# Start-up work of an attention and look-up FFN kernel in another order, and rounding by an integer write

## The chip, the cores and the metric

The kernel runs on one core of a Trainium2 chip. A core has five instruction streams: TensorE (PE, matrix products), VectorE (DVE), ScalarE (ACT), GpSimd (POOL) and SyncE (SP, which here only issues transfers). Each works through its own list in order and waits on semaphores. Transfers (DMA) run on 16 engines and are issued from the SP and ACT lists. The metric is the device time of one execution in microseconds. The kernel before took 281.17 us, the median of three runs (278.72 to 283.21).

## What is computed

1024 rows of 256 channels go through a gated cross attention over 1024 context rows, and then through a gated FFN whose weights are given as indices into a table of 16 entries.

```
q = (layernorm(x) @ Wq + bq) * 0.25;  k, v = ctx @ Wkv + bkv         # 16 heads of 16 channels
fq(x, axis): s = max(max|x| over axis / 127, 1e-8);  clip(round(x / s), -127, 127) * s
q = fq(q, per row and head);  k = fq(k, per row and head);  v = fq(v, per channel, over all rows)
attn = softmax(q @ k.T);  attn = round(attn / (max / 255)) * (max / 255)
x = x + tanh(g_xattn) * ((attn @ v) @ Wp + bp)
gate = y @ lut[gate_idx].T;  up = y @ lut[up_idx].T                  # y = layernorm(x), 688 channels
x = x + tanh(g_ffn) * ((silu(gate) * up) @ lut[down_idx].T)
```

## The kernel before

The attention is worked off in 128 **units**, unit u being head `u % 16` of the row tile `u // 16` (8 tiles of 128 rows). For a unit PE makes 128x1024 scores (L1105), DVE takes their minimum for the bias of the exponential (`max_unit`, L893), ACT takes the exponential (`exp_unit`, L720), SP issues a transposing DMA for every two units (`transpose_probs`, L396, 512 KB), and PE multiplies by v six units later (L1139). Every engine has a function `beside(u)` that puts other work behind unit u, so the lists of the engines are written by hand from tables of unit numbers.

**Decoding the FFN weights** is such other work. The three index matrices (0 gate, 1 up, 2 down) are each loaded as 32-bit integers (688 KB), converted to 16 bits on ACT (`indices_to_16_bits`, L656), written to DRAM by SP (`keep_indices`, L409, 344 KB), and read back four times over by SP, in two or three chunks (`spread_indices`, L417). DVE compares a chunk with the entry numbers and so writes one-hot **marks**: there are nine **blocks** b0 to b8 (three per matrix), each made by four compares (`mark_places`, L882), and two mark buffers, so that block b needs block b-2 decoded. PE multiplies the marks by **pickers**, a small table of the entries split in three 16-bit parts (`make_pickers`, L828 to L834, once), in 30 **pieces** (`decode_weights`, L1214; three pieces per block for gate and up, four for down). ACT copies each piece's sums from PSUM (`store_parts`, L729), and POOL adds the three parts (`add_parts`, L554 and L556). Block b0 is marked ahead of unit 0; piece i from 3 on has its marks at unit i - 2. A piece is decoded at the unit after its block is marked at the earliest, one a unit: pieces 0 to 2 at units 1 to 3, the last (29) at unit 31. Until then the scores have two PSUM buffers, since the third, S[2], is the decode's; from unit `TRIPLE` = 34 on they have three.

**Ahead of unit 0** the keys are made in four blocks of 256 rows: PE projects, DVE finds the largest value, scales, divides and rounds (`quantise_keys`: the last instruction, L847, adds and subtracts 1.5 * 2**23), POOL multiplies by the scale (`scale_keys`, L502), ACT writes the upper fp16 part twice (`first_part`, L674), DVE the rest (`second_part`, L853), POOL copies that (`repeat_lower_part`, L508), and SP transposes (L376). The queries of tile 0 take a like way over POOL (`quantise_q`, four steps) and SP (L388). v is projected transposed, its largest values are taken on DVE (L866), and POOL rounds it with two instructions per half (`integers_of_v`, L512 and L514). Tile 0 is normalised first: DVE gives a first guess of 1/std (`guess_rstd`, L807 to L814), POOL improves it (`invert_std`, L474 to L480) and ACT applies it. Sums and squares of the other tiles are taken on ACT (L702, L707). `SPREADS`, `KEEPS`, `TO_16_BITS`, `X_UNITS` and `query_unit` say at which unit a step stands.

## Time and profile before

| | |
|---|---|
| median of 3 runs | 281.17 us |
| the profiled execution's own time | 280.28 us |
| its span in the trace | 278.4 us |
| busy: PE, DVE, ACT, POOL | 237.8, 235.1, 213.2, 161.7 us |
| granted PE clock, mean | 0.945 of full speed |
| first unit on DVE | at 37.63 us |
| unit 32 on DVE | at 110.63 us |
| end of the last exponentials and the tail | from about 250 us |

A unit takes about 2.3 us between 37.63 and 110.63 us (32 units in 73.0 us) and about 1.46 us after that. To read the rows: the first number is the start in us from the span's start, the second the busy time; a bracket says how long the engine had been idle before and who released it ("[1.43 <-DMA ...]"). "x4" is a run of four instructions merged. `<-` in a name is output from input.

### The profile page before, as it was taken

Reading aid. Unit: us, or ns where it says so; the run is one execution under the profiler, and the core shown is the slowest. Engines: PE = TensorE matmul, PEld = TensorE weight load, DVE = VectorE, ACT = ScalarE, POOL = GpSimd, SP = SyncE. Lnnn points to the kernel's source line nnn. Section 1 sums busy time; section 2 is a strip of 40 time slices with the busy share of each in tenths; the row PEclk is TensorE's granted clock in tenths of the full one; section 3 lists DMA queues with packets and bytes.
Section 4 is the critical chain, followed back from the end, with each engine's and each line's share of the span. In section 5 each row is a group of like instructions: output and inputs, shape, how many; then the busy total and the mean of one; then the engine's idle time right before and its main releaser. Section 6 shows DMA issues by size and latency. Waiting matters only on the chain.

```text
span 278.4 us, 7164 instructions
## 1 busy us (share of the span) xinstructions
PE 237.8 (85%) x2662; PEld 172.0 (62%) x2662; DVE 235.1 (84%) x462; ACT 213.2 (77%) x417; POOL 161.7 (58%) x292
## 2 busy tenths in 40 slices
PE   7999036957886989799998899999999999989996
PEld 7753015645664766576576567567656766659885
DVE  3696988879999999788998999899899989994514
ACT  0454946878976788889899879979989999994423
POOL 1458594868879754884673485377457533543430
PEclk9999757899888699899999999999999999999999
DMA  7649999899998997989999999999999999996001
GB/s 247 202 177 209 209 312 257 122 256 212 239 182 200 163 141 154 161 134 239 182 198 196 231 195 169 266 180 219 210 209 209 198 236 202 203 171 137 10 2 38
DMA packets 164501, 52.03 MB, mean 187 GB/s; under 512 B 159346, under 2 KB 162548, under 8 KB 164340
## 3 DMA queue, kind: packets, MB, share of 16 engines
q1 hardware_dynamic: 161888, 49.49, 93.5%
q10 hardware_dynamic: 2580, 2.10, 2.3%
q8 instruction: 21, 0.34, 0.5%
q14 instruction: 12, 0.10, 0.1%
HBM read 9.63 MB, written 2.11 MB: 42 GB/s over the span
## 4 chain that ended last, share of the span: by engine, by line
PE 25%; ACT 24%; issue 11%; DVE 4%; POOL 2%; DMA 2%; DVEq 0%; ACTq 0%
ACT work L720 10%; ACT spread L720 9%; PE B L1189 7%; PE A L1139 4%; PE S L1105 3%; ACT vT L755 3%; PE S L1177 3%; DVE ctxT_sb L893 3%; DMA ctxT_sb<-work 2%; PE B L1177 2%; PE A L1145 1%; DVE marks L882 1%; PE A L1250 1%; PE B L1168 1%; PE S L1189 1%
## 5 line engine op out<-in xcount | busy, mean ns | idle before, releaser
L893 DVE TENSOR_SCALAR_CACHE_REDUCE ctxT_sb<-S 128x1024 f16<-128x1024 f32 x128 | 152.8, 1218 | 10.8 <-PE S L1105 10.4
L720 ACT ACTIVATE work<-S,ebias 128x1024 uint16<-128x1024 f32 x80 | 88.9, 1113 | 19.3 <-DVE ctxT_sb L893 19.2
L1105 PE MATMUL S<-keysT,qT 64*128 64x512 f16 x256 | 51.6, 404 | 26.3 <-ACT work L720 12.8
L720 ACT ACTIVATE spread<-S,ebias 128x1024 uint16<-128x1024 f32 x48 | 53.1, 1112 | 3.5 <-DVE ctxT_sb L893 3.2
L1105 PEld LDWEIGHTS S<-keysT,qT 64*128 64x128 f16 x256 | 12.2, 93 | 45.6 <-ACT work L720 18.9
L578 POOL TENSOR_TENSOR vT<-vT 128x256 f32<-128x256 f32 x21 | 15.3, 728 | 41.9 <-ACT vT L755 41.9
L882 DVE TENSOR_SCALAR marks<-spread,group_sb 128x1792 bf16<-128x1792 bf16 (+3 forms) x36 | 30.8, 872 | 4.2 <-DMA spread<-idx_dram 2.8
L1214 PE MATMUL S<-pickers,marks 128*128 128x96 bf16 (+1 forms) x536 | 32.7, 224 | 0.1
L1214 PEld LDWEIGHTS S<-pickers,marks 128*128 128x128 bf16 (+1 forms) x536 | 28.8, 109 | 3.9 <-issue 3.5
L1177 PE MATMUL B<-yT,wg 128*128 128x128 f32 x144 | 25.7, 302 | 0.8
L554 POOL TENSOR_TENSOR parts<-parts 128x160 f32<-128x160 f32 (+2 forms) x30 | 17.4, 579 | 13.8 <-ACT parts L729 13.6
L1177 PE MATMUL B<-yT,wu 128*128 128x128 f32 x144 | 22.6, 281 | 0.0
L1177 PEld LDWEIGHTS B<-yT,wg 128*128 128x128 f32 x144 | 19.3, 194 | 5.4 <-ACT yT L742 2.6
L1177 PEld LDWEIGHTS B<-yT,wu 128*128 128x128 f32 x144 | 19.6, 198 | 0.0
L1139 PEld LDWEIGHTS A<-vint,spread 128*128 128x128 f16 x384 | 13.0, 96 | 9.2 <-issue 7.9
L1189 PE MATMUL B<-wd,vT 128*128 128x256 f32 x72 | 18.4, 392 | 0.0
L565 POOL TENSOR_SCALAR nt<-rs,half 128x1 f32<-128x1 f32 x21 | 7.2, 343 | 18.2 <-DVE rs L930 16.8
L1139 PE MATMUL A<-vint,spread 128*128 128x16 f16 x384 | 16.1, 170 | 1.0 <-ACT qz L685 0.7
L582 POOL TENSOR_TENSOR vT<-vT 128x256 f32<-128x256 f32 x21 | 15.3, 731 | 1.8
L720 ACT ACTIVATION_READ_ACCUMULATOR work<-S,ebias 128x1 f32 x80 | 15.8, 198 | 0.0
L729 ACT COPY parts<-S 128x480 f32<-128x480 f32 (+2 forms) x30 | 15.3, 509 | 0.4 <-POOL wg L556 0.4
L1189 PEld LDWEIGHTS B<-wd,vT 128*128 128x128 f32 x72 | 12.7, 190 | 1.2
(178 smaller groups left out, 443.7 us busy)
## 6 DMA issues: line engine op xcount, KB each, us to landing
idx_dram<-idx SPq DMA_DIRECT2D x3, 344.0 KB, 6.6
ctxT_sb<-ctxT SPq DMA_DIRECT2D x2, 512.0 KB, 3.7
spread<-idx_dram SPq DMA_DIRECT2D x1, 1024.0 KB, 6.2
out<-x_sb SPq DMA_DIRECT2D x8, 128.0 KB, 2.0
spread<-idx_dram SPq DMA_DIRECT2D x2, 480.0 KB, 4.7
x_sb<-x ACTq DMA_DIRECT2D x1, 896.0 KB, 14.2
spread<-idx_dram SPq DMA_DIRECT2D x2, 448.0 KB, 5.4
spread<-idx_dram SPq DMA_DIRECT2D x1, 896.0 KB, 7.1
```

The costliest lines, as they stand in the source:

```text
L554: pool.tensor_tensor(part(0), part(0), part(1), ALU.add).then_inc(s["sum_step"], 1)
L578: pool.tensor_tensor(gu[:, 1, :], gu[:, 0, :], gu[:, 1, :], ALU.mult).then_inc(s["gated_ready"], 1)
L582: pool.tensor_tensor(h, h, gu[:, 1, :], ALU.mult).then_inc(s["h_ready"], 1)
L720: nc.scalar.activation(probs[pair_buffer(p)][:, j, :], score_buffer(u)[:, :], ACT.Exp, bias=ebias[u % 3][:, :], scale=-1.0, accum_out=psum ...
L729: nc.scalar.copy(parts[i % 2][0:rows, :, 0:cols], decode_bank(i)[0:rows, 0:3 * PARTS].rearrange("p (e c) -> p e c", e=3)[:, :, 0:cols]).th ...
L882: last = nc.vector.tensor_scalar(hot[b % HOTS][v][:, 0:width], spread[m % 2][:, first:first + width], group_sb[:, v:v + 1], None, ALU.is_e ...
L893: nc.vector.tensor_scalar(junk[:, u % 2, :], score_buffer(u)[:, :], math.log(PMAX), None, ALU.add, ALU.min, accum_out=ebias[u % 3][:, :]). ...
L1105: last = nc.tensor.matmul(score_buffer(u)[:, c * HALF:(c + 1) * HALF], qT[t % 2][c * R:(c + 1) * R, h, :], keysT[c * R:(c + 1) * R, h, :], ...
L1139: last = nc.tensor.matmul(O[:, h * D:(h + 1) * D], probsT[pair_buffer(p)][:, j, i, :].bitcast(fp16), vint[:, i, h * D:(h + 1) * D], start= ...
L1177: last = nc.tensor.matmul(bank[:, half, (c - a) * P:(c - a + 1) * P], w[:, k, c * P:(c + 1) * P], yT[:, k, :], start=(k == 0), stop=(k == ...
L1189: last = nc.tensor.matmul(down_bank(p), h[:, c * P:(c + 1) * P], wd[:, c, :], start=(c == 0), stop=(c == FCH - 1))
L1214: last = nc.tensor.matmul(target, hot[block % HOTS][v][:, first + g * rows:first + (g + 1) * rows], pickers[:, v, :, :], start=(v == 0), s ...
```

## The change

Two things are done. **Rounding:** keys are multiplied by the inverse scale straight into a 16-bit integer tile (the write rounds), and ACT converts that to fp32; v is likewise written as 16-bit integers, now by DVE, and POOL only converts them to fp16. **Order:** the load of `entry` goes from fifth to third place, the load of x tiles 1 to 7 from ACT's list to SP's, the second index matrix is loaded, converted, kept and partly spread before unit 0, the pickers are made right behind the biases, b0 and also b1 are marked ahead of unit 0, and pieces 0 to 2 are decoded there. One step of the queries of tile 0 goes from POOL to ACT. The scaling of `bp` and `Wp` and one clearing go from ahead of the units to units 5, 8 and 11.

```diff
-    SPREADS = {3: (1, 0), 6: (1, 1), 10: (2, 0), 16: (2, 1)}
+    SPREADS = {5: (1, 1), 9: (2, 0), 15: (2, 1)}
-    AHEAD = len(of_block(0))
+    EARLY = len(of_block(0))
+    AHEAD = EARLY + len(of_block(1))
-    UNIT_OF = {**{i: 0 for i in range(AHEAD)}, **{i: u for u, i in PIECE_AT.items()}}
+    UNIT_OF = {**{i: -1 for i in range(AHEAD)}, **{i: u for u, i in PIECE_AT.items()}}
-    DECODE_AT = {}
+    DECODE_AT = {i - EARLY: i for i in range(EARLY)}
+        BIAS_UNIT, PROJECTION_UNIT, CLEAR_UNIT = 5, 8, 11
-        X_UNITS = {3: 1, 7: 2, 11: 3, 14: 4}
-        TO_16_BITS = {0: 1, 2: 2}
+        X_UNITS = {4: 1, 7: 2, 11: 3, 14: 4}
+        TO_16_BITS = {5: 2}
-            return 4 if n == 1 else (n - 2) * H + 12
+            return 5 if n == 1 else (n - 2) * H + 12
-        KEEPS = {1: 1, 4: 2}
+        KEEPS = {6: 2}
...
 SP
             keep_indices(0)
+            load_indices(1)
             spread_indices(0, 0)
-            for b in range(KB):
-                transpose_keys(b)
+            sp.dma_start(x_sb[:, 1:NT, :], x...)
+            transpose_keys(0)
+            spread_indices(0, 1)
+            transpose_keys(1)
+            transpose_keys(2)
             transpose_q(0)
-            for m in range(1, MATS):
-                sp.dma_start(idx_sb[m], idx[m, :, :])
-            spread_indices(0, 1)
-            for m in V_ORDER:
-                transpose_v(m)
+            transpose_keys(3)
+            keep_indices(1)
             spread_indices(0, 2)
+            transpose_v(V_ORDER[0])
+            spread_indices(1, 0)
+            transpose_v(V_ORDER[1])
+            load_indices(2)
...
 POOL
             def integers_of_v(m):
-                pool.wait_ge(s["v_step"], 4)
-                pool.tensor_scalar(vT[:, m, :], vT[:, m, :], vinv[:, m:m + 1], ROUND, ALU.mult, ALU.add)
-                pool.tensor_scalar(vTint[:, m, :], vT[:, m, :], -ROUND, 1.0, ALU.add, ALU.mult)
+                pool.tensor_scalar(vTint[:, m, :], vTint[:, m, :].bitcast(i16), 1.0, 0.0, ALU.mult, ALU.add)
...
-            quantise_q(0, 2)
+            quantise_q(0, 3)
             repeat_lower_part(3)
-            quantise_q(0, 3)
+            clear_weights(0)
+            clear_weights(1)
             means()
+            add_parts(0)
             for m in V_ORDER:
                 integers_of_v(m)
             variances()
-            ... (the scaling of bp_sb and wp_sb)
+            add_parts(1)
             invert_std(1, 1, NT)
-            clear_weights()
...
 ACT
+            def integers_of_keys(b):
+                act.wait_ge(s["krounded"], b + 1)
+                nc.scalar.copy(kint[:, b, :], kint16[:, b, :])
+            def upper_part_of_q():
+                nc.scalar.copy(qparts[:, :, :, 0, :], heads(qq[:, :])...)
             indices_to_16_bits(0)
+            integers_of_keys(0)
             norm_x([0])
+            integers_of_keys(1)
             first_part(0)
             store_xnT(0)
+            integers_of_keys(2)
             first_part(1)
             store_qz(0)
             first_part(2)
+            integers_of_keys(3)
+            indices_to_16_bits(1)
+            upper_part_of_q()
             first_part(3)
...
+            store_parts(0)
             ... (the squares of tiles 1 to 7)
+            store_parts(1)
...
 DVE
-                chain(nc.vector.tensor_tensor(heads(kint[:, b, :]), heads(bank), wide(kinv[:, :], 2 * H), ALU.mult), "k_step", n + 4)
-                nc.vector.tensor_scalar(kint[:, b, :], kint[:, b, :], ROUND, ROUND, ALU.add, ALU.subtract)
+                nc.vector.tensor_tensor(heads(kint16[:, b, :]), heads(bank), wide(kinv[:, :], 2 * H), ALU.mult)
+            def round_v():
+                for m in V_ORDER:
+                    nc.vector.tensor_scalar(vTint[:, m, :].bitcast(i16), vT[:, m, :], vinv[:, m:m + 1], None, ALU.mult)
...
             split_biases()
+            make_pickers()
             dve.wait_ge(s["in_x0"], 16)
             guess_rstd()
...
             second_part(2)
+            mark_places(0, range(VP // 2, VP), False)
             second_part(3)
-            make_pickers()
+            dve.wait_ge(s["kq_ready"], KB)
+            mark_places(0, range(VP // 2), True)
             largest_v(0)
             largest_v(1)
             scale_v()
+            round_v()
-            dve.wait_ge(s["kq_ready"], KB)
-            mark_places(0, range(VP))
+            mark_places(1, range(VP), True)
...
 PE
+            for i in range(EARLY):
+                decode_weights(i)
             for u in range(NU):
```

By these tables piece i from 6 on has its marks at unit i - 5, pieces 3 to 5 are decoded at units 0 to 2, the last piece at unit 28, and `TRIPLE` is 32.

**Place 1: DVE behind the biases.** In the lists below `vT` holds the biases at first, `ident` is the identity and `stats`, `mv`, `var`, `bits`, `rstd` are the steps of `guess_rstd`. Before:

```order
L823 CAST bias_parts<-vT 1x512
L807 BN_STATS stats<-x_sb 128x6
L808 BN_AGGR mv<-stats 128x2
L809 TENSOR_SCALAR var<-mv 128x1
L813 TENSOR_SCALAR bits<-var 128x1
L814 TENSOR_SCALAR rstd<-bits 128x1
L843 TENSOR_REDUCE kmax<-A 128x32
```

And now:

```order
L862 CAST bias_parts<-vT 1x512
L867 TENSOR_REDUCE same_row<-ident 128x32
L868 CAST entry_hi<-entry 128x4
L869 TENSOR_TENSOR entry_rest<-entry,entry_hi 128x4
L870 CAST entry_hi<-entry_rest 128x4
L871 TENSOR_TENSOR entry_rest<-entry_rest,entry_hi 128x4
L872 CAST entry_hi<-entry_rest 128x4
L873 TENSOR_TENSOR pickers<-same_row,entry_hi 128x384
L846 BN_STATS stats<-x_sb 128x6
L847 BN_AGGR mv<-stats 128x2
```

The seven instructions of the pickers now stand ahead of the guess of 1/std and so of the whole key chain.

**Place 2: DVE ahead of unit 0.** `spread` are the indices, `marks` the marks, `ctxT_sb` is here only the place where the instruction of a unit puts a result that nobody reads. Before:

```order
L834 TENSOR_TENSOR pickers<-same_row,entry_hi 128x384
L866 TENSOR_REDUCE vmax<-vT 128x1 x2
L870 TENSOR_SCALAR vscale<-vmax 128x2
L871 RECIPROCAL vinv<-vscale 128x2
L1003 TENSOR_SCALAR tg2h<-tg 128x1
L882 TENSOR_SCALAR marks<-spread,group_sb 128x1792 x4
L893 TENSOR_SCALAR ctxT_sb,ebias<-S 128x1024 x2
```

And now:

```order
L892 TENSOR_TENSOR work<-zq_both,work 128x2x16x16
L928 TENSOR_SCALAR marks<-spread,group_sb 128x1792 x2
L892 TENSOR_TENSOR work<-zq_both,work 128x2x16x16
L928 TENSOR_SCALAR marks<-spread,group_sb 128x1792 x2
L905 TENSOR_REDUCE vmax<-vT 128x1 x2
L914 TENSOR_SCALAR vscale<-vmax 128x2
L915 RECIPROCAL vinv<-vscale 128x2
L910 TENSOR_SCALAR vTint<-vT,vinv 128x1024 x2
L1055 TENSOR_SCALAR tg2h<-tg 128x1
L928 TENSOR_SCALAR marks<-spread,group_sb 128x1792 x4
L939 TENSOR_SCALAR ctxT_sb,ebias<-S 128x1024
```

Eight compares and two roundings of v stand ahead of unit 0 now, where there were four compares; two compares of b0 stand ahead of the last `second_part`.

**Place 3: SP ahead of the first units.** `wg` and `wu` are the room for the index matrices 0 and 1. Before:

```order
L409 DMA idx_dram<-idx 128x1376
L417 DMA spread<-idx_dram 128x1x1792
L376 DMA_TRANSPOSE keysT<-work 128x16x128 x4
L388 DMA_TRANSPOSE qT<-qparts 128x16x128
L430 DMA wu<-idx 128x1376
```

And now:

```order
L414 DMA idx_dram<-idx 128x1376
L430 DMA wu<-idx 128x1376
L422 DMA spread<-idx_dram 128x1x1792
L435 DMA x_sb<-x 128x7x256
L381 DMA_TRANSPOSE keysT<-work 128x16x128
L422 DMA spread<-idx_dram 128x1x1792
L381 DMA_TRANSPOSE keysT<-work 128x16x128 x2
L393 DMA_TRANSPOSE qT<-qparts 128x16x128
L381 DMA_TRANSPOSE keysT<-work 128x16x128
L414 DMA idx_dram<-idx 128x1376
```

Three plain loads now stand ahead of or between the five transposes that unit 0 waits for, and the queries go ahead of the last key block.

## Rows read from the trace of the kernel before

**Rows 1.** Busy us by stretch: length, PE, PEld, DVE, ACT, POOL; clock, DMA share, GB/s
```profile
0.00:37.63 37.63, 25.61 (x137) 17.01 (x137) 27.89 (x54) 17.06 (x45) 20.55 (x42) 0.91 0.81 212
37.63:110.63 73.00, 56.97 (x845) 42.27 (x844) 67.20 (x116) 57.80 (x108) 52.37 (x94) 0.86 1.04 202
```
**Rows 2.** Waits of DVE from 37 to 110.6: us in total, times, longest
```profile
DVE marks L882 <- DMA spread<-idx_dram: 2.8, 2, 1.4
DVE ctxT_sb L893 <- PE S L1105: 1.5, 5, 0.4
DVE marks L882 <- PE S L1214: 1.4, 1, 1.4
```
**Rows 3.** The page's groups: busy us, mean ns of one, idle before
```profile
L893 DVE TENSOR_SCALAR_CACHE_REDUCE ctxT_sb<-S 128x1024 f16<-128x1024 f32 x128 | 152.8, 1218 | 10.8 <-PE S L1105 10.4
L720 ACT ACTIVATE work<-S,ebias 128x1024 uint16<-128x1024 f32 x80 | 88.9, 1113 | 19.3 <-DVE ctxT_sb L893 19.2
L882 DVE TENSOR_SCALAR marks<-spread,group_sb 128x1792 bf16<-128x1792 bf16 (+3 forms) x36 | 30.8, 872 | 4.2 <-DMA spread<-idx_dram 2.8
L729 ACT COPY parts<-S 128x480 f32<-128x480 f32 (+2 forms) x30 | 15.3, 509 | 0.4 <-POOL wg L556 0.4
```
**Rows 4.** Timeline of DVE at the first units and at unit 32
```profile
33.27 4.03 DVE L882 TENSOR_SCALAR marks<-spread,group_sb 128x1792 bf16<-128x1792 bf16 x4
37.63 1.23 DVE L893 TENSOR_SCALAR_CACHE_REDUCE ctxT_sb<-S 128x1024 f16<-128x1024 f32 x1 [0.33 <-PE S L1105]
...
110.63 1.19 DVE L893 TENSOR_SCALAR_CACHE_REDUCE ctxT_sb<-S 128x1024 f16<-128x1024 f32 x1
```
**Rows 5.** Timeline of PE: scores of unit 0, and of unit 34
```profile
36.98 1.03 PE L1105 MATMUL S<-keysT,qT 64*128 64x512 f16 x4 [9.61 <-DMA qT<-qparts]
...
113.48 0.60 PE L1105 MATMUL S<-keysT,qT 64*128 64x512 f16 x4 [1.27 <-ACT parts L729]
```
**Rows 6.** Timeline of DVE ahead of unit 0
```profile
8.08 0.43 DVE L807 BATCH_NORM_STATS2 stats<-x_sb 128x6 f32<-128x256 f32 x1 [1.54 <-DMA x_sb<-x]
...
11.97 0.43 DVE L847 TENSOR_SCALAR marks<-marks 128x512 f32<-128x512 f32 x1
...
26.64 0.93 DVE L853 TENSOR_TENSOR work<-zq_both,work 128x512 f16<-128x512 f32 x1 [2.12 <-ACT work L674]
...
27.70 0.61 DVE L829 CAST entry_hi<-entry 128x4 bf16<-128x4 f32 x1
...
28.97 0.18 DVE L831 CAST entry_hi<-entry_rest 128x4 bf16<-128x4 f32 x1
...
30.56 2.34 DVE L866 TENSOR_REDUCE vmax<-vT 128x1 f32<-128x1024 f32 x2
```
**Rows 7.** Timelines of POOL and ACT ahead of unit 0
```profile
9.38 0.19 POOL L474 TENSOR_TENSOR step<-rstd 128x1 f32<-128x1 f32 x1 [7.48 <-DVE rstd L814]
...
13.22 1.06 POOL L502 TENSOR_TENSOR zq_both<-marks,kscale 128x512 f32<-128x512 f32 x1
...
10.55 1.34 ACT L656 CAST idx<-wg 128x1376 bf16<-128x1376 int32 x1 [2.27 <-DMA wg<-idx]
...
25.48 1.14 ACT L674 CAST work<-zq_both 128x512 f16<-128x512 f32 x2 [4.14 <-POOL zq_both L502]
```
**Rows 8.** Timeline of SP's list of transfers
```profile
11.91 0.33 SPq L409 DMA_DIRECT2D idx_dram<-idx  x1
20.15 0.53 SPq L417 DMA_DIRECT2D spread<-idx_dram  x1
20.72 10.62 SPq L376 DMA_TRANSPOSE keysT<-work  x4
```
**Rows 9.** DMA issues: what, queue, count, KB each, us to landing
```profile
x_sb<-x ACTq DMA_DIRECT2D x1, 896.0 KB, 14.2
entry<-lut SPq DMA_DIRECT2D x1, 2.0 KB, 7.5
idx_dram<-idx SPq DMA_DIRECT2D x3, 344.0 KB, 6.6
```

92 lines of the change are left out of this document (54 added, 38 removed).

## The prediction

> **What bounds the kernel now.** I read the busy times by stretch first, cut where unit 0 and unit 32 start on DVE [rows 4]. Ahead of unit 0 no engine is full: DVE is busy 27.9 of 37.6 us [rows 1]. From unit 0 to unit 32 DVE is busy 67.2 of 73.0 us and the next, ACT, 57.8 [rows 1]: DVE bounds this stretch, since it takes the minimum of each unit (1.22 us) and makes the marks (36 of them, 0.87 us each, eight blocks of four behind unit 0) [rows 3]. The list of waits says where the other 5.8 us are: 2.8 us for spread indices, 1.4 us for the decode that frees a mark buffer, 1.5 us for scores [rows 2]. After unit 32 the marks are gone and the change touches no step there, so what is won or lost by unit 32 should stay to the end. Two things count, then: when unit 0 starts, and how long 32 units take.
>
> What does unit 0 start on? Two rivals end within 0.4 us: the scores stood ready at 36.98 plus their own time, released by the landing of the queries' transpose, after 9.6 us of idle PE [rows 5], and DVE had just ended the four marks of b0 (33.27 to 37.30) and waited 0.33 us [rows 4]. The transposes are a queue of their own: the first key block is issued at 20.72, because SP had stood until 20.15 on the landing of the kept indices issued at 11.91 (8.2 us), and four of them take 10.62 us of SP [rows 8], 2.65 us each.
>
> **The parts, against the profiled execution's 280.28 us** (span 278.4, so 1.9 us lie around it; it is 0.9 us under the median of 281.17).
>
> *Block b1 leaves the unit stretch.* Gross it is four marks, 4 x 0.87 = 3.5 us of DVE [rows 3]. The schedule closes up by three units, so units 25 to 27 have no marks. There DVE would need 1.22 us a unit, but ACT still copies parts: 1.11 + 0.51 = 1.62 us a unit [rows 3]. So the three units cost 3 x 1.62 = 4.9 us in place of 3 x 1.22 + 3.5 = 7.1 us: **-2.2 us**. Bounds: -3.5 if ACT is not met, -1.5 if PE and the copies line up badly.
>
> *The waits for spread indices and the first decode.* Both come from work that stands too near its use: b1 is marked at unit 1 and its chunk was issued behind the queries' transpose; b2 waits for pieces 0 to 2, decoded at units 1 to 3. Now b1's chunk is issued behind the first key block, and pieces 0 to 2 are decoded before unit 0. That is up to 2.8 + 1.4 = 4.2 us [rows 2]. What is late next: b3 needs matrix 1, whose keep SP issues only behind the last key transpose; kept takes 6.6 us to land [rows 9], with SP standing on it, then the chunk of 896 KB. With unit 0 near 39, unit 4 is near 48, and the chunk lands there or a little after. I leave 1.0 us of wait: **-3.2 us**, bounds -4.2 and 0.
>
> *Third score buffer from unit 32.* PE waited 1.27 us for the last copy of parts at unit 34 [rows 5]; the last copy is now three units ahead of the switch. DVE had some slack there, so I count half: **-0.6 us**, bounds -1.3 and 0.
>
> *The start, first line: the key chain.* The pickers now stand ahead of the guess of 1/std. DVE ends the biases at 6.54 and begins the guess when x tile 0 lands, at 8.08 after 1.54 idle [rows 6]. If the entries land near 7.0, the pickers fill that gap. They took 27.50 to 30.56 = 3.06 us, but tiny steps in them took 0.61 us next to busy POOL and 0.18 us at another moment [rows 6]; POOL is idle for 7.48 us until 9.38 [rows 7], so I take 2.0 to 3.1. The Trainium skill, "SBUF — State Buffer", section "SBUF: two separate sides", says that DVE and POOL take turns on a shared port pair for whole instructions; by that the pickers would cost the lower figure where they now stand, and the trace, with 0.61 and 0.18 us for the same cast, agrees. The guess then starts at 9.0 to 10.1, 0.9 to 2.0 us late, and with it POOL's improvement and the first `scale_keys` at 13.22 [rows 7]. Each key block loses the rounding on DVE (0.43 us [rows 6], four of them, 1.7 us in all) and gains a step on ACT of about 0.6 us, half of the 1.14 us that ACT takes for two such casts [rows 7]: a little longer in latency, less on DVE. ACT also gets, ahead of the last `first_part`, one index conversion (1.34) and the query copy (about 1.1, as a pair of casts of the same size) [rows 7]. It had 4.14 us of idle time there, until 25.48 [rows 7], but the conversion and the copy can only use what of it lies behind the last integer step, some 1 us; so `first_part(3)`, which ended at 26.62, comes 1 to 2 us late, and the last `second_part` starts near 28.2. There on DVE stand `second_part` (0.7), two marks of b0 (2 x 1.0 [rows 4]), the largest v (2.34 [rows 6]), the scales (about 0.4), two roundings of v, and four marks of b1 (4 x 0.8 to 1.0). The rounding is not in the trace: by L847, twice as long a row, it is 2 x 0.43 less a start = 0.7 us each [rows 6], and no more than a minimum's 1.22 [rows 3]; I take 0.7, as it too reads one fp32 tile from SBUF. Sum: 28.2 + 0.7 + 2.0 + 2.3 + 0.4 + 1.4 + 3.6 = 38.6 (two marks of b0 were taken into the 2.12 us in which DVE idled before 26.64 [rows 6]). POOL's way for v gets shorter, and it is hidden: v is used six units later.
>
> *The start, second line: the transposes.* The kept indices should land sooner, since x (896 KB, 14.2 us to landing on ACT's queue [rows 9]) no longer runs beside them: 8.2 us becomes about 6 (6.6 is the median of three [rows 9]), near 17.8. Then the first chunk and x go out on SP. At 212 GB/s with a DMA share of 0.81 [rows 1] a full share is 262 GB/s, so x is 3.4 us and a chunk of 448 KB 1.7 us. If the key transposes had to let all of that through first, the first would run from 17.8 + 1.7 + 3.4 = 22.9, where before it ran from 20.7 + 1.7 = 22.4; the second chunk adds 1.7. That is +2.2 us on 36.98 and the 0.4 us of the scores, so unit 0 at 39.6; if x runs beside, +0 to +0.5. I take +1.0, 38.4.
>
> The Trainium skill speaks for the worse of these: "DMA: Bandwidth & Descriptors", section "Queues, rings and completion order", has one ring per issuing engine on each of the 16 DMA engines, taken in order within the ring and in turns between rings. By it x on SP's ring stands wholly ahead of the keys, and the sum would be 0.5 us worse (unit 0 at 39.6). Only 14.2 us for x next to 8.2 us for the smaller keep speaks of turns, and no row here shows two such loads in one ring.
>
> The two lines overlap and the later counts: **+1.4 us** (unit 0 at 39.0), bounds -1.0 (entries early, kept early) and +6 (below).
>
> Sum: -2.2 - 3.2 - 0.6 + 1.4 = -4.6, so 275.7; I write 276.0. The scalings of `bp` and `Wp` cost nothing: POOL is busy 52.4 of 73.0 us [rows 1], and if that cover were gone they are about 1.4 us.
>
> **The rivals.**
>
> *A. The head does not get later and the waits all go.* For it: DVE has 9.7 us idle ahead of unit 0 [rows 1], and what is added there (3.6 + 1.4 - 1.7) is 3.3. Against it: two steps more stand in each chain. Time: -4.2 - 2.2 - 1.3 with a start 0.3 later, 280.28 - 7.4 = 272.9.
>
> *B. The entries come late: slower than before.* The load took 7.5 us from its issue at fifth place [rows 9]. If that is mostly its own (128 rows of 16 bytes) and not its place, it lands at 9.2 or later, the pickers run to 12.3, the guess to 13.5, and POOL begins 4.1 us later than 9.38 [rows 7]. Everything that follows moves: POOL's twelve steps, `scale_keys`, the query projection behind tile 0, the last key block. With the ACT steps on top unit 0 is at 37.63 + 4.1 + 1.5 = 43.2, +5.6. Against the -6.0 of the other terms that is -0.4; it decides from a start at 43.6 on, which one more microsecond on the chain gives: 281.0. For it: the load is as slow as those of similar size, against it: x tile 0, ahead of it before, was there at 8.08 [rows 6], so a queue in order would have it sooner.
>
> *C. SP's queue holds the exponentials.* Ahead of the first transposed pair now stand a keep, two chunks, both halves of v and the third index matrix, and SP stands 6.6 us [rows 9] on the keep. The first pair must be back for the exponential of unit 6, about 52 us. At 262 GB/s these 2.9 MB are 11 us from 34.5 on: landing near 50. If it lands at 55, 3 us of the gain are gone: 279.
>
> *D. The order moves waits but not the end*, since something else bounds the stretch: 280. Against it stand the 67.2 of 73.0 us [rows 1].
>
> **From these to the numbers.** Forecast 0.50 (with 273.0 to 279.0 of its own), A 0.28, B 0.12, C 0.07, D 0.03. A measurement of this kernel can tell about 2% from no change, 5.6 us. Faster by more than that: nearly all of A and a quarter of the forecast, 0.39. Slower by more than 2%, over 285.9: a fifth of B and a little else, 0.04. The range reaches from 271.5 (A with the bounds of its terms) to 281.5 (B), with the median of before 0.9 above the profiled time at its upper end.
>
> **What would show it.** Unit 0 on DVE between 38 and 40 us, unit 32 between 105 and 107, and from there the same distance to the end as before. The list of DVE's waits between them should have the two rows for spread indices and decode down to about 1 us. The pickers should start near 7 and take under 3.1; if they start behind 9, B is right. The key transposes should be issued before 20 and the queries' ahead of the last key block. The roundings of v should be near 0.7. I am wrong on the mechanism if unit 0 starts later than 41 or DVE waits over 3 us for scores or for spread indices in units 1 to 8.

## The result: 2.2% slower

The changed kernel takes 287.23 us (median of 4 runs), beside it the kernel before 281.98: ratio 1.0216 (95% interval 1.0114 to 1.0318). It is slower beyond the interval; whether by more than 2% these runs can't say. The forecast of 276.0 and its range were wrong. Some executions of a kernel lie over 1.5% above its fastest; ratios leave them out, and where the profiled one was such (`c_load5`, `f_m34`), only its start ahead of unit 0 is read. The profiled execution took 287.25 us, its span is 285.5.

Busy time by stretch, cut again where unit 0 and unit 32 start on DVE (columns as in [rows 1]):

```profile
0.00:42.57 42.57, 31.20 (x193) 21.07 (x193) 28.48 (x56) 22.02 (x53) 21.70 (x46) 0.90 0.88 224
42.57:115.46 72.89, 58.01 (x793) 42.31 (x793) 63.05 (x113) 56.50 (x107) 51.45 (x96) 0.80 0.94 178
```

So unit 0 starts at 42.57 instead of 37.63 (+4.9 us), and 32 units take 72.9 us instead of 73.0, though DVE has 4.2 us less to do in them (63.05 for 67.20 [rows 1]). The other 2.3 us of the span come behind unit 32: its distance to the span's end is 170.0 us, before 167.8. (4.9 - 0.1 + 2.3 = 7.1, and 278.4 + 7.1 = 285.5.) That last part lies within the scatter of single profiled runs, as shown further down. The waits of DVE in the unit stretch:

```profile
DVE ctxT_sb L939 <- PE S L1155: 7.6, 8, 2.2
DVE marks L928 <- DMA spread<-idx_dram: 1.7, 1, 1.7
```

The waits for indices and decode fell from 4.2 to 1.7 us as forecast, and those for scores rose from 1.5 to 7.6 [rows 2]. The groups of the page have the durations of before [rows 3]; the idle time ahead of the minima is larger (17.5 for 10.8), and so is that ahead of ACT's copies (3.3 for 0.4):

```profile
L939 DVE TENSOR_SCALAR_CACHE_REDUCE ctxT_sb<-S 128x1024 f16<-128x1024 f32 x128 | 152.9, 1219 | 17.5 <-PE S L1155 17.0
L762 ACT COPY parts<-S 128x480 f32<-128x480 f32 (+2 forms) x30 | 15.3, 510 | 3.3 <-POOL wu L567 1.7
```

The unit stretch in parts, from the starts on DVE in us:

| units | before | changed |
|---|---|---|
| 0 to 4 | 9.24 | 7.36 |
| 4 to 8 | 13.16 | 12.66 |
| 8 to 12 | 8.60 | 9.07 |
| 12 to 16 | 10.06 | 11.43 |
| 16 to 25 | 18.42 | 18.98 |
| 25 to 28 | 5.60 | 4.43 |
| 28 to 32 | 7.92 | 8.96 |

So the first eight units and units 25 to 28 did get faster, by 3.5 us together, and the other stretches gave 3.4 us back.

DVE ahead of unit 0 (answers to [rows 4] and [rows 6]):

```profile
9.10 0.29 DVE L867 TENSOR_REDUCE same_row<-ident 128x32 f32<-128x128 f32 x1 [2.21 <-DMA entry<-lut]
9.31 0.17 DVE L868 CAST entry_hi<-entry 128x4 bf16<-128x4 f32 x1
...
10.80 0.42 DVE L846 BATCH_NORM_STATS2 stats<-x_sb 128x6 f32<-128x256 f32 x1
...
25.32 0.69 DVE L882 TENSOR_REDUCE kmax<-S 128x32 f32<-128x512 f32 x1 [1.12 <-PE S L1094]
...
31.25 1.26 DVE L892 TENSOR_TENSOR work<-zq_both,work 128x512 f16<-128x512 f32 x1 [1.32 <-ACT work L700]
...
33.98 2.33 DVE L905 TENSOR_REDUCE vmax<-vT 128x1 f32<-128x1024 f32 x2
36.75 1.69 DVE L910 TENSOR_SCALAR vTint<-vT,vinv 128x1024 int16<-128x1024 f32 x2
38.42 4.23 DVE L928 TENSOR_SCALAR marks<-spread,group_sb 128x1792 bf16<-128x1792 bf16 x4
42.57 1.21 DVE L939 TENSOR_SCALAR_CACHE_REDUCE ctxT_sb<-S 128x1024 f16<-128x1024 f32 x1
```

The entries land near 9, the pickers take 1.8 us, and the guess of 1/std starts at 10.80, 2.7 us late. POOL and ACT show the same delay, 2.7 and 2.0 us (against [rows 7]):

```profile
12.08 0.19 POOL L487 TENSOR_TENSOR step<-rstd 128x1 f32<-128x1 f32 x1 [10.19 <-DVE rstd L853]
```
```profile
12.52 1.34 ACT L678 CAST idx<-wg 128x1376 bf16<-128x1376 int32 x1 [3.64 <-DMA wg<-idx]
...
30.09 1.13 ACT L700 CAST work<-zq_both 128x512 f16<-128x512 f32 x2
```

The index conversion on ACT does not stand behind the pickers, so something other than DVE's order is late there too. PE, first of the kernel before, at the query projection (L1069) and the last key projection (L1038):

```profile
16.07 1.13 PE L1069 MATMUL A<-wq_sb,xnT 128*128 128x256 f32 x4 [0.46 <-ACT xnT L667]
...
17.55 1.99 PE L1038 MATMUL S<-wkv_sb,ctxT_sb 128*128 128x256 f32 x8
```

and of the changed one, with the scores of unit 0:

```profile
16.67 0.41 PE L1113 MATMUL A<-ident,xn 128*128 128x128 f32 x2 [1.39 <-ACT xn L682]
...
18.40 2.07 PE L1119 MATMUL A<-wq_sb,xnT 128*128 128x256 f32 x4 [1.32 <-ACT xnT L689]
21.15 3.38 PE L1088 MATMUL S<-wkv_sb,ctxT_sb 128*128 128x256 f32 x8
...
40.77 0.81 PE L1155 MATMUL S<-keysT,qT 64*128 64x512 f16 x4 [2.76 <-issue]
```

PE ran dry twice behind tile 0 (1.39 and 1.32 us), and then the same two projections took 2.07 and 3.38 us instead of 1.13 and 1.99: the clock had fallen from 2.4 towards 1.2 GHz (granted 0.77 over 15 to 30 us, before 1.00). The last key projection ends at 24.53 instead of 19.54, 5.0 us late: 2.7 us of the late tile and 2.3 us of the slower projections. SP's list (against [rows 8]) and the landings (against [rows 9]):

```profile
13.88 0.33 SPq L414 DMA_DIRECT2D idx_dram<-idx  x1
...
16.39 0.53 SPq L422 DMA_DIRECT2D spread<-idx_dram  x1
...
19.54 4.33 SPq L381 DMA_TRANSPOSE keysT<-work  x1
...
32.18 2.77 SPq L393 DMA_TRANSPOSE qT<-qparts  x1
```
```profile
idx_dram<-idx SPq DMA_DIRECT2D x3, 344.0 KB, 3.5
...
x_sb<-x SPq DMA_DIRECT2D x1, 896.0 KB, 7.2
...
entry<-lut SPq DMA_DIRECT2D x1, 2.0 KB, 7.3
```

### The profile page after: what moved, and what is told of

Same layout as the page of the kernel before. It is cut to its first block, busy times and chain, and to the rows that moved or that the text cites. A ratio compares the mean times of both kernels' runs of the same rounds, so it can differ in the third digit from the quotient of the medians.

```text
span 285.5 us, 7166 instructions
## 1 busy us (share of the span) xinstructions
PE 245.8 (86%) x2662; PEld 177.1 (62%) x2662; DVE 231.8 (81%) x460; ACT 216.3 (76%) x422; POOL 158.5 (56%) x289
## 4 chain that ended last, share of the span: by engine, by line
PE 25%; ACT 21%; issue 8%; DMA 4%; POOL 1%; DVE 0%; ACTq 0%
ACT work L753 9%; ACT spread L753 8%; PE B L1239 7%; PE A L1189 4%; PE S L1155 3%; ACT vT L788 3%; PE S L1227 3%; DMA spread<-spread 3%; DMA zq_both<-work 2%; PE B L1227 1%; PE A L1195 1%; PE A L1300 1%; PE B L1218 1%; PE S L1239 1%; PE A L1119 1%
## 5 line engine op out<-in xcount | busy, mean ns | idle before, releaser
L939 DVE TENSOR_SCALAR_CACHE_REDUCE ctxT_sb<-S 128x1024 f16<-128x1024 f32 x128 | 152.9, 1219 | 17.5 <-PE S L1155 17.0
L753 ACT ACTIVATE work<-S,ebias 128x1024 uint16<-128x1024 f32 x80 | 88.9, 1114 | 17.2 <-DVE ctxT_sb L939 16.7
L1155 PE MATMUL S<-keysT,qT 64*128 64x512 f16 x256 | 53.0, 413 | 16.5 <-ACT work L753 11.9
L1264 PE MATMUL S<-pickers,marks 128*128 128x96 bf16 (+1 forms) x536 | 34.5, 231 | 4.1 <-DVE marks L928 2.9
L1264 PEld LDWEIGHTS S<-pickers,marks 128*128 128x128 bf16 (+1 forms) x536 | 30.5, 113 | 9.2 <-issue 4.6
L1155 PEld LDWEIGHTS S<-keysT,qT 64*128 64x128 f16 x256 | 12.3, 93 | 34.8 <-ACT work L753 15.9
L565 POOL TENSOR_TENSOR parts<-parts 128x160 f32<-128x160 f32 (+2 forms) x30 | 16.3, 545 | 16.1 <-ACT parts L762 16.0
L1239 PE MATMUL B<-wd,vT 128*128 128x256 f32 x72 | 19.6, 411 | 0.0
L1189 PE MATMUL A<-vint,spread 128*128 128x16 f16 x384 | 16.3, 171 | 1.9 <-DMA spread<-spread 1.5
L1239 PEld LDWEIGHTS B<-wd,vT 128*128 128x128 f32 x72 | 13.5, 201 | 1.5
```

Source lines behind the costliest of these rows:

```text
L565: pool.tensor_tensor(part(0), part(0), part(1), ALU.add).then_inc(s["sum_step"], 1)
L753: nc.scalar.activation(probs[pair_buffer(p)][:, j, :], score_buffer(u)[:, :], ACT.Exp, bias=ebias[u % 3][:, :], scale=-1.0, accum_out=psum ...
L939: nc.vector.tensor_scalar(junk[:, u % 2, :], score_buffer(u)[:, :], math.log(PMAX), None, ALU.add, ALU.min, accum_out=ebias[u % 3][:, :]). ...
L1155: last = nc.tensor.matmul(score_buffer(u)[:, c * HALF:(c + 1) * HALF], qT[t % 2][c * R:(c + 1) * R, h, :], keysT[c * R:(c + 1) * R, h, :], ...
L1189: last = nc.tensor.matmul(O[:, h * D:(h + 1) * D], probsT[pair_buffer(p)][:, j, i, :].bitcast(fp16), vint[:, i, h * D:(h + 1) * D], start= ...
L1239: last = nc.tensor.matmul(down_bank(p), h[:, c * P:(c + 1) * P], wd[:, c, :], start=(c == 0), stop=(c == FCH - 1))
```

## The experiments

Unit times below are starts on DVE in the profiled run; a ratio is against the kernel before in the same series. Four kernels with the same start-up (the one before, and `f_m8`, `f_m34`, `f_m348` below) have unit 0 at 37.63 to 38.19, so a difference of half a microsecond in unit 0 says nothing.

**The entries' load.** First, the changed kernel with the pickers behind the second key block (`a_pick`):

```diff
             split_biases()
-            make_pickers()
...
             quantise_keys(1)
+            make_pickers()
             second_part(0)
```

> The changed kernel with the pickers moved from ahead of the guess of 1/std to behind the second quantise_keys, where DVE stood idle for 2.3 us. Theory 1 (the entries land at 9.0 us, so the pickers hold up the guess, POOL's improvement and the key chain): the guess starts at 8.7 to 9.0 in place of 10.8, unit 0 on DVE at 39.5 to 40.5 in place of 42.6, time 2 to 3 us less. Theory 2 (PE's clock fell to half while it waited for tile 0, and that stretched the query and the last key projection): part of the clock drop goes too, since PE waits less, so more than 3 us. Theory 3 (the rest of the new work ahead of unit 0 on ACT and DVE sets the start): under 1 us.

Ratio 1.0172 (1.0081 to 1.0264), unit 0 at 42.98, where theory 1 wanted 39.5 to 40.5. The start wins nothing: the guess begins at 10.65, now released by x tile 0 itself. So the pickers had cost it little: in the changed kernel the tile landed near 10.3 (issued at 2.42, 7.9 us to landing) and the guess began at 10.80. Next the kernel before with nothing but the load moved (`b_load3`), and with load and pickers moved (`b_pick`):

```diff
+            sp.dma_start(entry[:, :], lut...)
             sp.dma_start(x_sb[:, 0, :], x[0:P, :])
             sp.dma_start(idx_sb[0], idx[0, :, :])
-            sp.dma_start(entry[:, :], lut...)
             sp.dma_start(group_sb[:, :], group)
```

> The kernel before with nothing changed but the place of one load: the entries (2 KB in 128 rows of 16 bytes) issued third, ahead of x tile 0 and the first index matrix, the pickers where they were. Theory 1a (what costs is the load, which holds back the two behind it): x tile 0 lands near 10 us in place of 8.0, the indices near 12.5 in place of 10.5, the guess starts at 10 and the time is 2 us or more slower. Theory 1b (what costs are the pickers ahead of the guess): x tile 0 lands by 8.5, no change in time.

> The kernel before with one part of the change alone: the entries loaded in third place and the pickers right behind the biases. Theory 1: unit 0 starts 2 to 3 us later than 37.6, and the whole is 2 to 3 us slower. With the clock falling as well (theory 2): 4 to 5 us. Theory 3: no change or up to 1 us faster, since the pickers leave the crowded stretch ahead of unit 0.

`b_load3`: ratio 1.0169 (1.0133 to 1.0205), unit 0 at 41.46, +3.8 us from one moved line. DVE and PE of it:

```profile
10.69 0.43 DVE L807 BATCH_NORM_STATS2 stats<-x_sb 128x6 f32<-128x256 f32 x1 [3.76 <-DMA x_sb<-x]
```
```profile
16.76 0.41 PE L1063 MATMUL A<-ident,xn 128*128 128x128 f32 x2 [1.17 <-ACT xn L660]
18.49 2.08 PE L1069 MATMUL A<-wq_sb,xnT 128*128 128x256 f32 x4 [1.33 <-ACT xnT L667]
21.25 3.65 PE L1038 MATMUL S<-wkv_sb,ctxT_sb 128*128 128x256 f32 x8
```

x tile 0 is there at 10.69, before at 8.08 [rows 6], and the keep of the indices is issued at 14.16 instead of 11.91 [rows 8]: 2.6 and 2.3 us. The other 1.2 us of the 3.8 fit the slower projections, which are worth about a microsecond by runs below (argued, not shown for this kernel). (Its 32 units take 74.4 us, 1.4 more, with no step of theirs changed.) The trace of before had a late tile itself: `b_round`, `f_m8`, `f_m34` and `f_m348`, with the loads where they were, begin the guess at 6.98 to 7.39, so against them the moved load costs 3.3 to 3.7 us. `b_pick`: 1.022 (1.0127 to 1.0312), unit 0 at 42.21. The load alone costs 1.7%, and load and pickers what the whole change costs.

Then the changed kernel with the load fifth again and the pickers behind the second key block (`c_load5`), the same with ACT's conversion of the second index matrix behind `first_part(3)` (`c_load5act`), and the changed kernel with the load on ACT's list ahead of the query weights (`e_entact`):

```diff
-            sp.dma_start(entry[:, :], lut...)
...
+            act.dma_start(entry[:, :], lut...)
             act.dma_start(wq_sb[:, :, :], Wq...)
```

> The changed kernel with the entries loaded in fifth place again and the pickers behind the second quantise_keys. Theory 1a: x tile 0 is there at 8.1, PE's clock does not fall before 25 us, unit 0 starts at 38.5 to 40 and the time is 3 to 4 us below the changed kernel. If unit 0 stays beyond 41.5, what holds it is the new work on ACT and DVE ahead of it (theory 3).

> The same, and on ACT the conversion of the second index matrix (1.3 us) behind the last first_part instead of ahead of it. If ACT's order holds the last key block: unit 0 another 0.7 to 1.3 us earlier. If the transposes or the marks on DVE hold unit 0: within 0.4 us of the run without it.

> The changed kernel with only the entry load moved to ACT's list, ahead of the query weights; the pickers stay ahead of the guess of 1/std. Theory L (the load holds back what stands behind it in its own queue): x tile 0 lands near 8.0 and index matrix 0 near 10.5 again, while the query weights land some 2 us later, which nobody waits for; the pickers wait for the entries until 9 or 10 and the guess with them, so unit 0 is still late by 2 to 3 us: 42 to 42.5 goes to 41, 284 to 286. Rival D (the load slows all transfers of the 16 engines, wherever it is issued): x tile 0 still lands at 10 or later and nothing is won, 287.

(For `c_load5` the load stands as in the kernel before and the pickers as in `a_pick`.) `c_load5`: 1.0064 (1.0018 to 1.011); the guess starts at 7.12, the projections take 1.13 and 1.99 us again, unit 0 is at 40.52. `c_load5act`: 1.0106 (1.0063 to 1.0149), unit 0 at 40.11. Its time shows no gain from ACT's order; its last key projection happened to take 3.46 us, so its start can't settle it. `e_entact`: 1.013 (1.0076 to 1.0185), unit 0 at 43.99, where theory L wanted 41. Its SP, DVE and PE:

```profile
10.98 0.33 SPq L413 DMA_DIRECT2D idx_dram<-idx  x1
```
```profile
9.89 0.29 DVE L867 TENSOR_REDUCE same_row<-ident 128x32 f32<-128x128 f32 x1 [3.12 <-DMA entry<-lut]
```
```profile
17.46 0.41 PE L1113 MATMUL A<-ident,xn 128*128 128x128 f32 x2 [2.21 <-ACT xn L682]
19.19 1.94 PE L1119 MATMUL A<-wq_sb,xnT 128*128 128x256 f32 x4 [1.32 <-ACT xnT L689]
```

x tile 0, from issue to landing, first before, then in `b_load3`, then in `e_entact`:

```profile
x_sb<-x SPq DMA_DIRECT2D x1, 128.0 KB, 6.3
```
```profile
x_sb<-x SPq DMA_DIRECT2D x1, 128.0 KB, 8.2
```
```profile
x_sb<-x SPq DMA_DIRECT2D x1, 128.0 KB, 5.5
```

In the six kernels with the entries ahead of it on SP's list the tile takes 7.5 to 8.2 us, in the fourteen others 5.1 to 6.3. The keep of `e_entact` is issued at 10.98 instead of 13.88. So the same load on another list leaves both alone: what theory L says of the queue holds, the delay is one of SP's list. Its forecast for unit 0 missed: with the pickers still first, the guess waits for the entries themselves (it starts at 11.59), and PE loses its clock all the same.

**The clock as its own cause.** 26 and 24 matrix products whose result nobody reads, ahead of and behind the transposes of tile 0 (`a_warm`), and the same with the pickers later (`a_pickwarm`):

```diff
+            keep_warm(S[1], 26)
             pe.wait_ge(s["krounded"], 1)
             transpose_xn(0)
+            keep_warm(S[1], 24)
```

> The changed kernel with 26 and 24 small products that nobody reads on PE, ahead of and behind the transposes of tile 0, where PE stood idle for 1.4 and 1.3 us. Theory 2: the two projections that took 2.07 and 3.38 us at half clock take 1.1 and 2.0 us, the last key block is ready about 2.7 us earlier and unit 0 starts at 40 to 41. Theory 1 alone: unit 0 stays within 0.7 us of 42.6.

> Both edits, the pickers moved back and the small products. If the two causes add up: unit 0 at 37.5 to 38.5, 4 to 5 us less than the changed kernel, about the time of the kernel before. If they are one cause (the clock falls only because the pickers hold up tile 0): the same as with the pickers moved alone.

The clock stayed at 1.00 over 15 to 30 us and the projections took 1.13 and 1.99, yet unit 0 came only 0.6 us (41.95) and 1.3 us (41.65, against `a_pick`; its tile 0 also landed 0.7 us sooner) earlier, and the kernels took 1.0369 (1.0265 to 1.0473) and 1.0356 (1.0272 to 1.044). `d_pool` below gives a like price by chance: in the key chain it is the same program as `d_spread` and `d_warm`, but its last key projection ran at about half speed, and its unit 0 is at 41.74 instead of 40.40 and 40.48.

```profile
19.79 3.78 PE L1089 MATMUL S<-wkv_sb,ctxT_sb 128*128 128x256 f32 x8
```

So the clock explains about a microsecond of the start, and is not cured this way, since more is lost behind unit 32: 176.0 and 174.3 us from there to the span's end (before 167.8). The lost time stands in a few places: units 60 to 68 take 16.7 and 16.6 us (before 13.1), and in `a_warm` units 112 to 116 take 9.7 (before 5.0). In the four kernels with such products (`d_warm` and `d_all` follow below) PE waits behind unit 60 for a transposed exponential, 1.9 to 3.3 us at once (1.5 in the changed kernel), longest in `d_warm`:

```profile
155.26 0.36 PE L1189 MATMUL A<-vint,ctxT_sb 128*128 128x16 f16 x8 [3.34 <-DMA ctxT_sb<-work]
```

Why products at the start should make those transposes late stays open.

**The rounding.** The kernel before with only the rounding of the change (`b_round`), and `c_load5` with the rounding of before, that is the order alone without its harmful load (`e_order`); and `e_entact` with the rounding of before (`e_actorder`):

```diff
-                chain(nc.vector.tensor_tensor(heads(kint[:, b, :]), ...), "k_step", n + 4)
-                nc.vector.tensor_scalar(kint[:, b, :], kint[:, b, :], ROUND, ROUND, ALU.add, ALU.subtract)
+                nc.vector.tensor_tensor(heads(kint16[:, b, :]), ...)
```

> The kernel before with the other part of the change alone: keys and v rounded by being written as 16-bit integers, ACT converting the keys, all loads and all other steps where they were. By the prediction: within 1 us of the kernel before, unit 0 at 37.5 to 38.5. If the rounding is a cause of its own: unit 0 beyond 39 and over 1.5 us slower.

> The changed kernel with the entry load fifth again, the pickers behind the second quantised key block, and the rounding as before (1.5 * 2**23 added and subtracted on DVE for keys and on POOL for v): the new order alone, without its harmful load. If the order brings anything, it shows here. Theory S (the order pays only the cheaper head, since the unit stretch gives its gain back in waits for scores): unit 0 at 38.0 to 39.5, 32 units in 71 to 73 us, 279 to 282, ratio 0.99 to 1.00. Rival O (the order's own gain of the forecast exists and the rounding spoils it): unit 0 below 38.5, 32 units in 69 us or less, ratio 0.98 to 0.985. If the rounding costs nothing in this order, it reads like the version with the rounding, 1.006.

> The same as the last with the rounding as before. By the differences seen so far the rounding is worth 0.6 per cent, so 1.7 us less than the last: 283 to 284. If the rounding in this order hides behind other work, no difference.

`b_round`: 1.0064 (1.0025 to 1.0102), unit 0 at 40.19, so the rounding is a small cause of its own (0.6% or 1.8 us, where within 1 us was expected): the last `second_part` starts at 28.00 instead of 26.64 behind ACT's new conversions, and the rounding of v, which took the 0.7 us each that were forecast, stands on the path behind it:

```profile
34.69 1.42 DVE L882 TENSOR_SCALAR vTint<-vT,vinv 128x1024 int16<-128x1024 f32 x2
```

`e_order`: 1.0062 (1.0028 to 1.0097), unit 0 at 39.07, 32 units in 73.7 us. That start is near the forecast 39.0 by luck, since the 39.0 had 1.4 us of rounding in it, and this kernel has none. Still nothing is won: unit 1 starts at 41.90, where `d_spread` and `d_warm`, with the rounding, have it at 41.81 and 41.89, because POOL, which rounds v here, is late with the variances of tiles 1 to 7:

```profile
41.39 0.17 DVE L846 TENSOR_SCALAR bits<-var 128x7 int32<-128x7 int32 x1 [1.09 <-POOL var L509]
```

Without rounding it is no faster than `c_load5` with it, so in the new order no cost of the rounding is seen, and the order alone is 0.6% slower than before. `e_actorder` 1.0199 (1.0142 to 1.0256) against 1.013 shows no cost either. Rival O falls.

**The unit stretch, cures on `c_load5`.** The chunk (2, 0) spread two units earlier (`d_spread`), 22 idle matrix products behind the scores of units 0 to 3 (`d_warm`), POOL's parts of unit 0 ahead of the 1/std of tiles 1 to 7 (`d_pool`), and all three (`d_all`):

```diff
-    SPREADS = {5: (1, 1), 9: (2, 0), 15: (2, 1)}
+    SPREADS = {5: (1, 1), 7: (2, 0), 15: (2, 1)}
...
+                if u in (0, 1, 2, 3):
+                    keep_warm(AT, 22)
...
+            beside(0)
             invert_std(1, 1, NT)
-            for u in range(NU):
+            for u in range(1, NU):
```

> The changed kernel with the entries in fifth place and the pickers behind the second quantise_keys (the base of this set), and the first chunk of the third index matrix issued after unit 7 in place of 9. Theory S (this chunk is what became late next: DVE waited 2.8 us for it at b6): the wait falls under 1 us and unit 32 comes 1.5 to 2.8 us earlier than in the base. If another engine takes over (scores): under 0.7 us.

> The same base with 22 small products that nobody reads on PE behind the scores of each of units 0 to 3. Theory W (the clock is at half from 45 to 60 us and makes decode and transposes late, so that scores(6) and scores(7) come late): the granted clock there rises from 0.6 to over 0.9, DVE's waits for scores fall from 6.5 to 3 us, 2 to 3 us in all. If the waits come from ACT and POOL: the clock rises and the waits stay.

> The same base with POOL adding up piece 2 ahead of its improvement of 1/std for tiles 1 to 7 instead of behind it. Theory P (the 5 us of that improvement stand between ACT and a free parts buffer, so that ACT waits 1.6 us and the exponential of unit 3, the scores of unit 5 and so on come late): ACT's wait for POOL goes, unit 6 starts 1 to 2 us earlier. If norm_x for tiles 1 and 2 takes its place: no gain.

> The same base with all three. If they add up: the stretch from unit 0 to 32 falls from 71.7 us to about 67, which the prediction had, and the kernel is 2 to 4 us faster than the kernel before. If one wait only takes the place of another: over 70 us and no faster than the base by more than 1 us.

Ratios 1.0121 (1.0064 to 1.0178), 1.0146 (1.0118 to 1.0175), 1.0097 (1.0065 to 1.0129) and 1.0344 (1.0278 to 1.041). In `d_spread` the wait for indices is gone, but DVE's list of waits is this one row:

```profile
DVE ctxT_sb L939 <- PE S L1155: 9.9, 8, 2.8
```

32 units take 73.6 us. In `d_warm` the clock rose as wanted (granted 1.00 over 45 to 60 us) and 32 units take 70.7 us, but the waits for scores are still 6.8 us, and what was won was again lost later (171.9 us behind unit 32). `d_pool` needs 73.8 us for 32, with waits for scores of 8.5 us; `d_all` needs 71.8, not 67, and has the slow projections at its start and the late transposes behind unit 32 too. No cure brought a gain.

**What a microsecond of DVE is worth.** Last, the assumption under the forecast itself. From the kernel before, the compares of single blocks are cut to 16 columns, with every wait and product kept (so these kernels leave out part of the weights): block b8 (`f_m8`), b3 and b4 (`f_m34`), all three (`f_m348`).

```diff
+                    wide_ = 16 if b in (3, 4, 8) else width
-                    last = nc.vector.tensor_scalar(hot[b % HOTS][v][:, 0:width], ...)
+                    last = nc.vector.tensor_scalar(hot[b % HOTS][v][:, 0:wide_], ...)
```

> The kernel before with the four compares of the last block b8 (behind units 24 to 27) cut from 1408 to 16 columns, all waits and matrix products kept; it leaves the marks of that block mostly out, so the down weights are wrong. This isolates the term of the forecast 'a block leaves the unit stretch': 4 x 0.77 = 3.1 us less work of DVE, some 2.6 after the stubs. Theory F (as predicted: DVE bounds, then ACT with 1.62 us a unit): units 24 to 28 take 6.5 us in place of 7.2 and the end is 1 to 2 us earlier, ratio 0.993 to 0.996. Theory S (with two score buffers the scores of unit u wait for the exponential of u - 2, and a decode piece and projections on PE stand in between, so that a unit without marks takes 2.0 to 2.2 us, as in units 28 to 32 of the changed kernel): nothing is gained, DVE waits for scores instead, ratio 1.00.

> The kernel before with the eight compares of blocks b3 and b4 cut to 16 columns (units 8 to 15, half of the up weights are left out). 8 x 0.87 = 6.9 us less work of DVE, 6.1 after the stubs. Were DVE the only bound, 6 us would go; with ACT's 1.62 us a unit behind it, 2.5 to 3.5 (theory F, ratio 0.988 to 0.991); by theory S at most 1 us, ratio 0.997 to 1.00, and the waits for scores in these units grow by what the compares lose.

> Both at once, twelve compares: theory F 4 to 5 us less (0.982 to 0.986), theory S at most 1 us less (0.996 to 1.00).

Ratios 0.9988 (0.9948 to 1.0028), 1.0032 (0.9988 to 1.0076), 1.0004 (0.9971 to 1.0038). Between 37 and 110 us (no stretch of equal units, but near it) DVE is busy 60.12 us in `f_m348` and 66.94 before, and the time is the same: theory F, which wanted 0.982 to 0.986, falls, as it does in `f_m34`; for `f_m8` its 0.993 to 0.996 touches the interval. In `f_m348` the waits for scores grow to 7.9 us where before had 1.5 [rows 2], 6.4 us for the 6.8 us that DVE was spared. `f_m348` shows who takes the gain. Units 8 to 12 need 7.2 us instead of 8.6, and then units 12 to 16 need 13.3 instead of 10.1. Its PE at unit 16, and SP's list just before:

```profile
79.21 0.61 PE L1106 MATMUL S<-keysT,qT 64*128 64x512 f16 x2 [4.40 <-DMA qT<-qparts]
```
```profile
68.34 5.55 SPq L396 DMA_TRANSPOSE zq_both<-work  x1
73.95 3.15 SPq L388 DMA_TRANSPOSE qT<-qparts  x1
```

The queries of tile 1 are transposed behind a pair of exponentials that held SP 5.55 us, and unit 16 cannot start without them. PE waits for them in `b_load3` (2.06 us) and `b_round` (1.00 us) too, so unit 16 is never far from this bound.

## Why the prediction was wrong, step by step

*"The start, first line", +1.4 us forecast, +4.9 measured.* The step that failed first: "If the entries land near 7.0, the pickers fill that gap." They landed near 9.0, as rival B had it. But B took x tile 0 for unaffected, and I had read its arrival at 8.08 as a point against B. `b_load3` shows the opposite: 2 KB in 128 rows, issued ahead of the tile, hold it back 2.6 us and the index matrix 2.3 us. The cost of the load to what stands behind it was put at nothing, and it is the largest part of the loss. The pickers themselves were not in the way (`a_pick`), and took 1.8 us, a little under the 2.0 to 3.1, with casts of 0.17 us where POOL was idle. The Trainium skill, "DMA: Bandwidth & Descriptors", section "Queues, rings and completion order", has a ring per issuing engine, taken in order; `b_load3` (tile 0 in 8.2 us behind the entries) and `e_entact` (5.5 us, the entries on ACT's list) agree. I had used that rule for x on SP's list and not for the load that the change puts ahead of everything.

*What I left out of that line.* The clock. Tile 0 late means that PE idles behind it, and the projections then take 2.3 us longer. No term had that, though the profile of before showed 1.00 over this stretch, something to lose. Of the start it is 0.6 to 1.3 us (`a_warm`, `a_pickwarm`, `d_pool`), since other steps are late too.

*The rest of the line.* `second_part(3)` started at 31.25, forecast 28.2. From there on the sum held: 10.4 us forecast, 11.3 measured, with roundings of 0.85 us each (forecast 0.7) and four marks in 4.2 us (3.6). Taken apart by runs, unit 0 is at 37.63 before, at 39.07 with the order alone (`e_order`), at 40.4 to 40.5 with the rounding (`c_load5`, `d_spread`, `d_warm`) and at 42.57 with the moved load. So without the load the start would still have come about 1.4 us later than the 39.0.

*"The start, second line".* The keep landed in about 2.5 us, not 6 (issued 13.88, spread issued 16.39), and so made good most of its late issue: the key transposes began at 19.54, before 20.72. x on SP's list ahead of them did little harm: the first takes 4.33 us, before 3.46. (Unit 0 at 39.6, the worse case of this line, is 0.6 us above the 39.0, not 0.5.) This line ended before DVE's, as unit 0 followed DVE's last mark at once.

*"Block b1 leaves the unit stretch", -2.2 us.* The three units without marks, 25 to 27, were forecast well: 4.9 us, and they took 4.43. But before they had taken 5.60 and not 7.1, since only three of the four compares of b8, 0.7 to 0.9 us each, stood in them; and the next four units gave the gain back. PE and DVE of the changed kernel there:

```profile
106.60 1.11 PE L1218 MATMUL B<-wp_sb,oT 128*128 128x256 f32 x4
```
```profile
108.86 1.23 DVE L939 TENSOR_SCALAR_CACHE_REDUCE ctxT_sb<-S 128x1024 f16<-128x1024 f32 x1 [1.14 <-PE S L1155]
```

DVE is early, and waits for scores behind a projection of the tile and a decode piece. Units 28 to 32 take 8.96 or 8.97 us in the changed kernel and eleven variants of it, and 7.92 in the four that have the old one with all its marks. (These units are no measure of a unit without marks: DVE also normalises rows and PE projects queries in them.) So of -2.2 us about -0.1 was left. `f_m8`, `f_m34` and `f_m348` test the term alone: up to twelve compares less, no time less that can be measured. Over the profiled runs the 32 units scatter: 71.6 (`e_entact`), 71.7 (`a_pick`) and 73.7 us (`e_order`) with the new units, 71.5 (`b_round`), 73.0 and 74.4 (`b_load3`) with the old ones. A gain of 6 us would stand out of that; one of half a microsecond would not.

*"The waits for spread indices and the first decode", -3.2 us.* The mechanism was right (4.2 to 1.7 us; what is left stands at 76.5 us, for the first chunk of the third matrix, and not at unit 4, where I had left 1.0), the worth was wrong: 6.1 us of new waits for scores. What was won by unit 8 (2.4 us) was lost in units 8 to 16 (1.8 us), where DVE waits for that chunk. One of their chains can be read in the changed kernel at unit 6. POOL:

```profile
48.40 0.20 POOL L493 TENSOR_TENSOR rstd<-rstd,step 128x7 f32<-128x7 f32 x1
...
48.84 0.45 POOL L565 TENSOR_TENSOR parts<-parts 128x128 f32<-128x128 f32 x1
49.37 0.96 POOL L567 TENSOR_TENSOR wg<-parts 128x128 f32<-128x128 f32 x1
```

ACT, PE and DVE:

```profile
50.41 0.56 ACT L762 COPY parts<-S 128x480 f32<-128x480 f32 x1 [1.56 <-POOL wg L567]
```
```profile
52.14 0.61 PE L1155 MATMUL S<-keysT,qT 64*128 64x512 f16 x2 [2.26 <-ACT work L753]
...
54.40 1.80 PE L1264 MATMUL S<-pickers,marks 128*128 128x96 bf16 x20
```
```profile
56.78 1.23 DVE L939 TENSOR_SCALAR_CACHE_REDUCE ctxT_sb<-S 128x1024 f16<-128x1024 f32 x1 [2.16 <-PE S L1155]
```

POOL's 1/std for tiles 1 to 7 stands ahead of the parts, ACT waits 1.56 us for the parts' buffer with the next exponential behind it, PE waits 2.26 us for that exponential, its clock falls (granted 0.56 over 45 to 60 us, before 0.89), a decode piece takes 1.80 us instead of 1.01, and DVE waits 2.16 us. Yet to put POOL right (`d_pool`) or the clock (`d_warm`) or the spread (`d_spread`) brought no gain in the end.

*"Third score buffer from unit 32", -0.6 us, and nothing else behind it.* The mechanism was right and the size too small: units 32 to 36 take 4.55 us, before 5.58, and 4.54 or 4.55 in its eleven variants. The rest is scatter of single runs. From unit 32 to the span's end the kernels without idle products take 166.7 (`a_pick`) to 170.5 us (`d_spread`) in the new order and 167.6 (`b_load3`) to 169.5 us (`b_round`) in the old one, so the changed kernel's 170.0 against 167.8 shows no cost of the change.

*"DVE bounds this stretch".* This is the step under both gains, read from 67.2 busy of 73.0 us [rows 1]. The same row has a DMA share of 1.04, and PE waited 11.3 us for exponentials in that stretch, in 14 waits. That DVE's work does not set the pace is shown by `f_m348`. What does is a reading of the waits and not shown: a loop over two score buffers (minimum, exponential, scores two units on), with PE's decode pieces and projections between, together with the transposes of exponentials and queries through one list. How much belongs to the loop, how much to the DMA engines, the runs do not separate.

*The rivals.* B was the nearest: unit 0 at 43.2 forecast, 42.57 measured. Its condition held (entries at 9), but its way was another: it had the pickers run to 12.3 and POOL begin 4.1 us late, where they ended at 10.88, half a microsecond after the tile had landed, and POOL was 2.7 us late. That the numbers are near is luck, made up by the clock and the rounding. The kernel came out slower than its 281.0 because the gains set against it (6 us) were none. Its chance of 0.12 was too small, and 0.04 for slower by over 2% far too small, since it asked for a failure of two terms that both hung on one untested assumption. C and D: the first transposed pair was issued at 46.53 without harm; D's "The order moves waits but not the end" is what happened in the unit stretch, at 0.03.

## What to carry to other kernels

Before work taken away is counted as a gain, look at what stands behind it: here three units won 1.2 us, and the next four waited 1.0 us longer for another engine. An engine that is busy 92% of a stretch need not bound it; cut its work by a stub, keep the waits, and see whether the time moves. And a load costs what it does to the loads behind it on its list: put small ones of many rows behind those that the first chain waits for.
